# Two layers of cross-attention, experts and attention on one core: the last attention batch reordered, and the routing's middle group of three experts made four

## The edit

In the last attention batch (15), the output product of batch 14 is taken in pieces: its first 128 rows as three pieces among the groups 1 and 2, its second 128 rows behind the scores of group 3. VectorE and GpSimd get an order of their own for that batch: GpSimd divides group 2 ahead of group 3's subtraction, and a wait ahead of the sums asks for one group less. In the routing the middle group holds experts 1 to 4 and the late group 5 to 7, whose matrix keeps four places, one of them zero. Three of the eight weight subtractions of GpSimd move out of the routing, behind the first gather of the experts' block, and others trade places between rounds. Five spare matmuls are put ahead of the last `down` product.

```diff
-            def output(b, bank, first, last_group):
+            def output(b, bank, first, last_group, tiles=range(TT)):
...
-                for t in range(TT):
+                for t in tiles:
...
-                    last = output(b, bank, 3 if final(b) else 0, GROUPS)
+                    last = output(b, bank, 3 if final(b) else 0, GROUPS, range(1, TT) if next_to_last(b) else range(TT))
...
+            def last_batch(beta, g):
+
+                bank = job_bank(beta, 2, 0)
+                if g == 1:
+                    sim(beta, 1)
+                    before = before_last(beta, 2, 0)
+                    pe.wait_ge(out[before[0]], count(*before))
+                    output(beta.shift(-1), bank, 0, 2, range(1))
+                    transposes(beta.shift(-1), 3)
+                    job(beta, 1, 2)
+                    values(beta.shift(-1), 3)
+                elif g == 2:
+                    sim(beta, 2)
+                    output(beta.shift(-1), bank, 2, 3, range(1))
+                    transposes(beta, 0)
+                    output(beta.shift(-1), bank, 3, 4, range(1))
+                    values(beta, 0)
+                    sim(beta, 3)
+                    transposes(beta, 1)
+                    job(beta, 2, 0)
+                else:
+                    values(beta, 1)
+                    job(beta, 3, 3)
+
             def block_of(beta):
                 for g in range(GROUPS):
                     (b, g1), (b2, g2) = groups(beta, g)
                     ending = final(beta.shift(-1))
+                    if final(b) and g:
+                        last_batch(beta, g)
+                        continue
                     if ending and g >= 2:
...
+                    ahead = final(b) and g == GROUPS - 1
+                    if ahead:
+                        normalise(b, g - 1)
                     if b.real():
                         shift(b, g1)
                     if g == 0 and beta.shift(-1).real():
                         normalise(beta.shift(-1), GROUPS - 1)
-                    if g and b.real():
+                    if g and b.real() and not ahead:
                         normalise(b, g - 1)
+                    if g == 0 and final(beta.shift(-1)):
+                        rsqrt(1, beta.shift(-2))
+                        add_output_bias(beta.shift(-1))
                     if g == 2 and beta.shift(1).real() and beta.shift(1).at_least(1):
                         rsqrt(0, beta.shift(1))
-                    if g == 2 and beta.shift(-1).real():
+                    if g == 2 and beta.shift(-1).real() and not next_to_last(beta.shift(-1)):
                         rsqrt(1, beta.shift(-1))
-                    if b.real() and g == (2 if final(b) else 3):
+                    if b.real() and g == 3 and not final(b):
                         add_output_bias(b)
...
-                if b.at_least(1) or g >= 1:
-                    dve.wait_ge(normed, 2 * n)
+                if b.at_least(1) or g >= 2:
+                    dve.wait_ge(normed, 2 * n - 2)
...
+            def last_batch(beta, g):
+
+                if g == 1:
+                    add_bias(beta, 1)
+                    maxima(beta, 1)
+                    sums(beta, 0)
+                elif g == 2:
+                    add_bias(beta, 2)
+                    maxima(beta, 2)
+                    out_rest(beta.shift(-1), 3)
+                    sums(beta, 1)
+                else:
+                    sums(beta, 2)
+                    add_bias(beta, 3)
+                    maxima(beta, 3)
+                    out_rest(beta, 0)
+                    sums(beta, 3)
+                    out_rest(beta, 1)
+                    job(beta, 2, 0)
+                    job(beta, 3, 3)
+                    dve.wait_ge(xn1_stored[beta.shift(-1).par], 16 * beta.shift(-1).turn)
+
             def block_of(beta):
                 for g in range(GROUPS):
                     (b, g1), (b2, g2) = groups(beta, g)
+                    if final(b) and g:
+                        last_batch(beta, g)
+                        continue
...
-        OF = ((0, 1), (1, 4))
+        OF = ((0, 1), (1, 5))
...
             beside(2)
+            pool.memset(late.A[:, 3, :, :], 0.0).then_inc(consts, 1)
...
                                         in_offset=bass.IndirectOffsetOnAxis(ap=slots[:, 0, q:q + 1], axis=0)).then_inc(first_gathered, 16)
-            for part in (5, 6, 7):
-                lower_expert(part)
...
             def one_hot(e):
-                n = 0 if e < 1 else 1 if e < 4 else 2
-                lo, hi = (OF + ((4, E),))[n]
+                n = 0 if e < 1 else 1 if e < 5 else 2
+                lo, hi = (OF + ((5, E),))[n]
...
             one_hot(2)
             one_hot(3)
+            one_hot(4)
             dve.wait_ge(grown_set, 2)
...
-            for e in range(4, E):
+            for e in range(5, E):
                 one_hot(e)
...
             gather(0, 1)
+            for part in range(4 - FIRST_LOW, 4):
+                w, cols = part // 2, slice((part % 2) * HID, (part % 2 + 1) * HID)
+                nc.gpsimd.tensor_tensor(up_l[1][:, w, cols], wraw[1][:, w, cols], up_h[1][:, w, cols].bitcast(F32),
+                                        ALU.subtract).then_inc(up_lo, 1)
...
+                    if isinstance(e, int) and e == 1:
+                        pe.wait_ge(up_lo, FIRST_LOW)
+                    elif not (isinstance(e, int) and e == 0):
                         pe.wait_ge(up_hi, 2 * e - 2)
-                        pe.wait_ge(up_lo, 2 * e - 2)
+                        pe.wait_ge(up_lo, 2 * e - 2 + FIRST_LOW)
...
                     up(i, c, range(1, HT))
+                    pe.wait_ge(t_hi, 2 * E)
+                    pe.wait_ge(t_lo, 2 * E)
                     return
...
             expert_loop(pe, body)
+            for n in range(5):
+                nc.tensor.matmul(t_ps[n % 2][:, 0:D], ident[:, :], wg[:, 0, :], start=True, stop=True)
             down(E - 1, 1)
-            pe.wait_ge(t_hi, 2 * E)
-            pe.wait_ge(t_lo, 2 * E)
             for n in range(10):
                 nc.tensor.matmul(t_ps[n % 2][:, :], ident[:, :], wg[:, 0:2, :].rearrange("p e c -> p (e c)"), start=True, stop=True)
```

More of the change, by code:

```diff
@@ L234, in final, with next_to_last @@
             return isinstance(b.n, int) and b.n == B - 1
+        def next_to_last(b):
+            return isinstance(b.n, int) and b.n == B - 2
         def output_at(b, bank, t):
@@ L866, in block_of @@
                             job(beta, g, n)
-                    if final(b) and g == GROUPS - 1:
-                        sums(b, g)
                     if b2.real():
@@ L890, in block_of @@
                             dve.wait_ge(xn1_stored[d.par], 16 * d.turn)
-                        if not final(b):
-                            normal_x1(d)
+                        normal_x1(d)
             pipeline(dve, block_of)
@@ L989, in route @@
         consts, quarter_set = sem("consts"), sem("quarter_set")
-        BLOCKS, ONES_F, ONES, BEFORE, NUMBERS, KEEP, VALUES, OWN = 3, 4, 5, 7, 9, 11, 13, 16
+        BLOCKS, ONES_F, ONES, BEFORE, NUMBERS, KEEP, VALUES, OWN = 3, 4, 5, 7, 9, 11, 13, 17
         turn_made, turn_read = sem("turn_made"), sem("turn_read")
@@ L1006, in route @@
         EARLY = (("warm",), ("fold00",), ("fold01",), ("columns0",), ("columns1", "peak"), ("fold10",), ("fold11",), (), (), ("fold20",), ("fold21",))
-        THREES = (0, 0, 0, 0, 0, 0, 0, 3, 4, 2, 2, 6, 5, 6, 5, 6, 4, 3, 16, 18)
+        THREES = (0, 0, 0, 0, 0, 0, 0, 3, 3, 2, 2, 6, 6, 6, 6, 6, 4, 3, 16, 17)
         SHARES = {"v": 2, "k": 4, "w": 2}
@@ L1117, in _ @@
             beside(12)
+            lower_expert(2)
+            beside(13)
             lower_context(4)
-            beside(13)
-            lower_expert(2)
             beside(14)
+            lower_expert(3)
+            beside(15)
             lower_context(5)
-            beside(15)
-            lower_expert(3)
             beside(16)
@@ L1391, in _ @@
             lead_context(2)
-            read(6)
+            lead_expert(0)
             read(7)
-            lead_expert(0)
             lead_context(3)
+            lead_expert(1)
             read(8)
-            lead_expert(1)
+            lead_expert(2)
             read(9)
+            lead_expert(3)
             read(10)
@@ L1402, in _ @@
             read(12)
-            lead_expert(2)
+            read(13)
             lead_context(5)
-            read(13)
             read(14)
             lead_context(6)
-            lead_expert(3)
             read(15)
@@ L1908, in experts_and_second_layer @@
 def experts_and_second_layer(nc, io, x1_dram, xn1_dram, out_dram, ident, expert_max, expert_inv, weights, slots, xg, second, small, late):
+    FIRST_LOW = 3
     wraw, up_h, up_l, down_h, down_l = weights
@@ L1990, in gather @@
                 e = 2 * i + c
-                if e == 4:
+                if e == 5:
                     pool.wait_ge(late.slots_set, 3)
@@ L2058, in up @@
```

(16 more changed lines are left out.)

## The program it belongs to

```python
x = x + cross_attention(layernorm(x), ctx, mask)     # 16 heads of 64, 120 context rows, softmax over 120
# experts, on xn = layernorm(x) of all 4096 tokens
scores = (xn @ Wg.T).T                               # 8 experts x 4096
top_vals, token_idx = top_k(scores, 512)             # each expert takes its 512 best tokens
token_w = softmax(top_vals)
xg = xn[token_idx]
h = silu(xg @ W1.T) * (xg @ W3.T)                    # 512 wide
x = x.at[token_idx].add((h @ W2.T) * token_w)
x = x + attention(layernorm(x), ctx, side_bias)      # one head of 256
x = x + tanh(x @ (W @ A1 @ A2) + bias)
```

## Baseline

| | |
|---|---|
| median of 3 runs | 846.41 us |
| the profiled execution | 845.73 us |
| its span | 843.9 us |
| mean granted TensorE clock | 0.973 |
| TensorE matmuls (PE) busy | 797.5 us, 94% of the span |
| VectorE (DVE) busy | 605.6 us, 72% |
| GpSimd (POOL) busy | 470.0 us, 56% |
| ScalarE (ACT) busy | 462.9 us, 55% |

### Its profile

The page is one execution under the profiler, slowest core; times in us unless marked ns, Lnnn a source line. Parts: engine busy times, 40 slices in busy tenths (PEclk is TensorE's granted clock), DMA queues, the critical chain, the costliest instruction groups (busy, mean ns, idle before and its releaser), DMA issues. The chain is left out here.

```text
span 843.9 us, 18262 instructions
## 1 busy us (share of the span) xinstructions
PE 797.5 (94%) x6154; PEld 693.7 (82%) x6154; DVE 605.6 (72%) x1467; ACT 462.9 (55%) x1003; POOL 470.0 (56%) x503
## 2 busy tenths in 40 slices
PE   8989999999999999999999986989899999989995
PEld 8768889888888888888888865778788888958994
DVE  6577667666766776676676764889588889528994
ACT  5565574565565555556566453554345556426763
POOL 2565565556556555655565563554126777645664
PEclk9999999999999999999999999599799999999998
DMA  6402012102102102102100101710424456545652
GB/s 233 133 1 76 30 35 75 47 19 74 50 12 74 50 12 74 50 12 74 50 27 24 39 14 38 271 47 27 162 101 126 126 136 159 63 74 186 206 162 82
DMA packets 50653, 68.59 MB, mean 81 GB/s; under 512 B 8751, under 2 KB 44071, under 8 KB 49447
## 3 DMA queue, kind: packets, MB, share of 16 engines
q1 hardware_dynamic: 44455, 59.51, 21.7%
q0 software_dynamic: 6144, 8.39, 5.6%
HBM read 51.11 MB, written 16.78 MB: 80 GB/s over the span
## 5 line engine op out<-in xcount | busy, mean ns | idle before, releaser
L662 POOL TENSOR_TENSOR a_prob<-a_prob,a_negmax 128x480 f32<-128x480 f32 x128 | 123.5, 986 | 199.7 <-DVE a_negmax L834 199.7
L596 ACT ACTIVATE a_prob<-a_prob,a_rstd_b 128x240 f32<-128x240 f32 x256 | 112.9, 490 | 80.4 <-POOL a_prob L662 78.7
L670 POOL TENSOR_TENSOR a_prob<-a_prob,a_rden 128x480 f32<-128x480 f32 x128 | 123.6, 986 | 1.6 <-DVE a_rden L844 1.6
L706 DVE TENSOR_TENSOR a_otl<-ap_pv,a_oth 128x512 fp32r<-128x512 f32 x64 | 44.2, 691 | 109.2 <-ACT a_oth L587 109.2
L825 DVE TENSOR_TENSOR a_prob<-ap_sim,a_bias 128x480 f32<-128x480 f32 x128 | 77.6, 648 | 5.9 <-PE ap_sim L445 5.9
L445 PEld LDWEIGHTS ap_sim<-a_kt,a_qt 64*128 64x128 f32 x1024 | 62.2, 187 | 23.9 <-issue 22.7
L347 PE MATMUL ap_job<-a_xth,a_wqhi 128*128 128x256 f32 x256 | 77.5, 303 | 3.0 <-ACT a_v L557 1.7
L460 PE MATMUL ap_t<-ident,a_prob 128*120 128x128 f32 x512 | 69.4, 277 | 9.7 <-POOL a_prob L670 9.7
L834 DVE TENSOR_REDUCE a_negmax<-a_prob 128x4 f32<-128x480 f32 x128 | 76.9, 642 | 0.0
L842 DVE TENSOR_REDUCE a_den<-a_prob 128x8 f32<-128x960 f32 x64 | 73.1, 1142 | 1.9 <-POOL a_prob L670 1.9
L445 PE MATMUL ap_sim<-a_kt,a_qt 64*128 64x120 f32 x1024 | 74.0, 284 | 0.0
(11 more groups left out here) (335 smaller groups left out, 2297.0 us busy)
## 6 DMA issues: line engine op xcount, KB each, us to landing
expert_raw<-in_we SPq DMA_DIRECT2D x8, 1536.0 KB, 7.4
expert_raw<-x SPq DMA_DIRECT2D x32, 256.0 KB, 2.8
a_xt<-in_xt SPq DMA_DIRECT2D x16, 256.0 KB, 3.4
a_xin<-in_x SPq DMA_DIRECT2D x16, 256.0 KB, 4.1
a_xres<-in_x SPq DMA_DIRECT2D x16, 256.0 KB, 2.8
x<-a_x SPq DMA_DIRECT2D x16, 256.0 KB, 4.1
xn<-a_xn SPq DMA_DIRECT2D x16, 256.0 KB, 2.2
out<-tokens SPq DMA_DIRECT2D x16, 256.0 KB, 2.2
```

Source lines behind the costliest of these rows:

```text
L596: last = nc.scalar.activation(ap, ap, ACT.Exp, scale=rstd_x[b.par][:, t:t + 1])
L662: nc.gpsimd.tensor_tensor(ap, ap, negmax[g % 2][:, odd, :].unsqueeze(2).to_broadcast([P, TT * 2, J]), ALU.add).then_inc(shifted, 1)
L670: nc.gpsimd.tensor_tensor(ap, ap, rden[g % 2][:, odd, :].unsqueeze(2).to_broadcast([P, TT * 2, J]), ALU.mult).then_inc(normed, 1)
```

## Measured

Run time went down by 1.1%.

| | before | after |
|---|---|---|
| median | 846.36 us (4 runs) | 837.18 us (4 runs, 836.62 to 838.32) |
| ratio, 95% interval | | 0.9888 (0.9873 to 0.9903) |
| profiled execution | 845.73 us | 837.52 us |
| its span | 843.9 us | 835.8 us |
| mean granted TensorE clock | 0.973 | 0.979 |

The kernel is 9.2 us faster; the two profiled spans differ by 8.1 us, and that is what the traces can show. These are the busy times by stretch after the change, columns as in the earlier trace rows. Everything lies some 8 us earlier at the last expert, so 731-737 us answers to 740-746 us of before.

What follows compares the result with a forecast made beforehand. TensorE and the chain of waits between VectorE, ScalarE and GpSimd were taken to limit in turns. Attention 4.2, routing 3.2 and last expert 1.0 sum to 8.4 us, from 846.4 to 838.0 us, range 834.5 to 842.0.

Steps and rivals of the forecast that it cites:

- The last attention batch: 490-510 us: batch 14's output product in pieces fills TensorE's idle gaps, starting the last scores earlier; 4.2 of 5.9 us counted.
- The end of the routing: Routing's end: moved subtractions free VectorE, TensorE's middle product ends at 588 instead of 589.5 us, masking follows; 3.2 us counted.
- Both halves of the mechanism: Routing's end: VectorE ends about 4.2 us earlier without subtractions beside it; middle product takes 4.1 instead of 5.35 us.
- The last expert: 740-746 us: five spare matmuls in TensorE's 2.66 us idle time hold the clock; 1.0 of 1.3 us counted.
- The forecast way to slower: TensorE waits in program order for a subtraction or normalisation, moved subtractions stall the first expert; about 849 us, slower 0.04.

## Review

### Why the prediction was right in its sum, and where its steps missed

The forecast was 838.0 us (834.5 to 842.0); the measured time is 837.18 us. The main cause of the 9.2 us, about half of them, is the new order of the last attention batch: with the attention alone put back, the kernel took 841.86 us, 4.7 us more. The second is the end of the routing, and there above all the subtractions: with these alone put back, it took 841.12 us, 3.9 us more.

- **The last attention batch, counted at 4.2 us, gave 4.6 to 4.7.** The size was right, the mechanism only half. The prediction gave the gain to TensorE's product in pieces, which was to fill TensorE's idle time and bring the last scores and the softmax behind them forward. With the pieces alone, and VectorE and GpSimd in their old order, the scores did come at 496.76 us in place of 502.90, and the kernel took 846.67 us: nothing of the attention's gain, and 4.8 us more than with the old attention. VectorE's program had the output of batch 14 ahead of the last mask, so it stood 5.52 us for a product that the pieces had made later (503.79 us in place of 501.99). With the order of VectorE and GpSimd alone the kernel took 839.24 us. So the step that failed is the attribution. TensorE's idle time from 480 us to the turned scores was 12.13 us before, 14.18 with the pieces alone, 10.96 with the order alone and 8.88 with both: the order saves about 1.1 us by itself, and the pieces save 2.1 on top of it and cost 2.1 without it. By the medians the order alone is worth 2.6 us and the pieces on top 2.1, but the intervals of these runs overlap.
- **The rest of that lead is clock, and there the size was partly luck.** 3.25 of the 4.61 us are idle time; the other 1.36 are TensorE's busy time, 34.62 us at a mean granted clock of 0.97 in place of 35.98 at 0.93. Four traces of the changed attention have 34.56 to 38.31 us of it, so another execution could have shown that part as nothing.
- **The end of the routing, counted at 3.2 us.** Both halves of the mechanism held. The comparison that had taken 4.87 us took 0.68, and 4.94 again with the subtractions back. The Trainium skill, "GPSIMD Engine Reference", section 1, Specifications, says that GpSimd's SBUF interfaces are shared with VectorE and that VectorE instructions with two SBUF inputs contend for them; the trace agrees: this comparison reads two SBUF tiles and ran until 0.56 us after the last subtraction, while behind the move, beside 3.78 us of the same subtractions, the first gated product of the experts, which reads one input from PSUM, took 0.69 us (at 592.02), its usual time. By the records the comparison began 0.6 us ahead of the first subtraction (583.48 against 584.07) and was held all the same. Nor is it a matter of float16: in the experts' block before the change a float32 VectorE subtraction with two SBUF inputs took 3.44 us in place of 0.68, and it too ended 0.56 us after the GpSimd additions beside it (lines in the last section). The middle product took 4.12 us with 128 weight columns and 5.35 with 96, and it sets the end now. The Trainium skill, "TensorE: Matmul & The Clock Gate", section Weight-path perf modes — Fast Weight Load (FWL) and DoubleRow, says that a faster weight load is on when the number of weights is 128 and they aren't FP32; the trace agrees: one load of 96 float16 columns takes 257 ns in the records, one of 128 takes 148.
- **What that end was worth in the trace.** From the slots of expert 0 to those of the middle group it is 13.72 us before. After the change it is 11.88 us in the profiled run, where TensorE's granted clock was 0.68 in 570-575 us, so that the middle product started at 579.59 us, only 4.5 us earlier than before, though expert 0's slots were 5.55 us earlier. In the two traces of the same routing that kept the clock whole up to the middle product (those with only one side of the attention reordered) it is 10.54 us: a gain of 3.18, the counted 3.2. In the profiled run 0.94 us more came from the search ahead of it; runs with the same search code differ by 1.2 us there (48.94 to 50.15 us from the turned scores to the first slots, 49.88 before), so that is not put down to the change.
- **The last expert, counted at 1.0 us, gave 0.5 to 0.7.** The five spare matmuls were to hold the clock, and it did hold: 1.00 in the answering stretch in place of 0.78, and behind it, in 737-740 us, 0.62 without them. The mis-sized term is what TensorE's earlier end is worth: ScalarE's first scaling now waits for VectorE's gate weights, and GpSimd issues the four scatters at least 1.87 us apart. Without the five spare matmuls the last scatter came 0.68 us later.
- **The forecast way to slower did not come.** It had TensorE wait in program order for something that used to be ready, and the moved subtractions stall the first expert. The subtractions were done at 594.43 us, TensorE began the second expert's products at 605.41, and nothing in the trace waits for them. The loss of that kind was real only with half of the reordering, and on VectorE: the 5.52 us with the pieces alone.

The single prices (4.7, 3.9, 2.9 and about 0.7 us, each undone alone) add up to 12.2 us, more than 9.2. Four executions of one kernel spread by 1.7 to 5.7 us, and at the end of the routing the later of VectorE and TensorE counts, so that their prices overlap.

### What to carry to other kernels

Taking a long product to pieces on one engine brings its reader nothing while the reader's own program has that product's result ahead of the more urgent work: look at the order of every engine that touches the two chains, and change them together. When one elementwise instruction is several times longer than its kind, look at what GpSimd does in the same microseconds, and move that to a stretch where VectorE's instructions read one of their two inputs from PSUM. Before filling an idle engine to hold its clock, look at what else its reader waits for.

### What was not expected of the hardware

Stretches at half clock fall in different places from run to run of the same code. These are the busy times by stretch of the attention's end, whose code is the same in both, after the change and then with the subtractions back in the routing:

```profile
500.00:505.00 5.00, 3.35 (x29) 2.62 (x28) 1.32 (x3) 3.27 (x8) 2.17 (x3) 1.00 0.00 0
505.00:510.00 5.00, 5.00 (x44) 4.34 (x44) 4.35 (x13) 2.60 (x6) 3.17 (x4) 1.00 0.16 52
510.00:515.00 5.00, 5.00 (x44) 4.30 (x44) 2.17 (x6) 1.60 (x3) 0.74 (x1) 1.00 0.16 52
```

```profile
500.00:505.00 5.00, 3.35 (x30) 2.62 (x28) 1.67 (x3) 2.79 (x7) 2.66 (x3) 1.00 0.00 0
505.00:510.00 5.00, 5.00 (x25) 5.00 (x26) 3.96 (x12) 1.96 (x4) 2.69 (x4) 0.50 0.15 52
510.00:515.00 5.00, 5.00 (x37) 4.01 (x36) 1.34 (x3) 1.65 (x3) 1.21 (x1) 0.82 0.01 3
```

Ahead of it TensorE was busy for the same 3.35 of 5 us in both; one run kept 2.4 GHz (1.00), the other fell to 1.2 GHz (0.50), and from the last reciprocals to the output of batch 15 it then took 13.59 us in place of 10.39. So 3.2 us of that profiled execution (843.91 us, its median is 841.12) are such a fall, and a price of one or two us is better read from a chain of waits in the trace than from a single time.

VectorE is held beside GpSimd in the experts' block too, and the change leaves that as it was. These are VectorE's and GpSimd's timelines before the change; the subtraction took 0.68 us at 625.67.

```profile
619.78 3.44 DVE L2273 TENSOR_TENSOR e_hl<-e_hid,e_hh 128x512 fp32r<-128x512 f32 x1 [0.69 <-ACT e_hh L2187]
```

```profile
620.11 2.55 POOL L2027 TENSOR_TENSOR second_values<-second_values,second_value_bias 120x512 f32<-120x512 f32 x2
```

After the change the subtraction at 639.09 us took 3.36 us, beside GpSimd's additions from 638.78 on.

Also not expected: the late product got shorter, from 4.1 to 3.3 us, with 48 moving columns in place of 64 and the weight columns still 128.
